# A two-layer graph network on one core: the first node layer as 12 matmuls of 32 partitions on rows turned in 32 by 32 blocks

**Trace summary.** The page is one execution under the profiler, slowest core; times in us unless marked ns, Lnnn a source line. Parts: engine busy times, 40 slices in busy tenths (PEclk is TensorE's granted clock), DMA queues, the critical chain, the costliest instruction groups (busy, mean ns, idle before and its releaser), DMA issues.

```text
span 1194.7 us, 19187 instructions
## 1 busy us (share of the span) xinstructions
PE 1039.4 (87%) x6350; PEld 796.3 (67%) x6350; DVE 820.9 (69%) x3133; ACT 666.1 (56%) x1327; POOL 643.8 (54%) x614
## 2 busy tenths in 40 slices
PE   0988888987889999999999999999788887888972
PEld 0667676766767777777777777777566665666652
DVE  3765757577766878777777787877766676666650
ACT  0455645456655566565665656566655555555650
POOL 2712323333345766767777556777533367433565
PEclk9787979789988999999999999999889898988995
DMA  5312222223234443333444334345335544453310
GB/s 143 95 55 82 84 83 83 83 83 84 85 88 124 131 117 110 106 109 104 137 151 118 107 95 124 104 121 178 112 115 141 143 125 115 120 134 86 97 53 22
DMA packets 131669, 126.75 MB, mean 106 GB/s; under 512 B 104863, under 2 KB 107889, under 8 KB 131475
## 3 DMA queue, kind: packets, MB, share of 16 engines
q1 hardware_dynamic: 112372, 96.65, 27.4%
q0 software_dynamic: 19200, 28.89, 10.2%
HBM read 76.68 MB, written 49.57 MB: 106 GB/s over the span
## 4 chain that ended last, share of the span: by engine, by line
PE 74%; ACT 15%; DVE 4%; SPq 2%; DMA 2%; issue 1%; POOL 1%; POOLq 0%; DVEq 0%
PE F L550 33%; PE N L560 23%; PE F L544 8%; PE F L553 5%; ACT z L760 4%; ACT zx L760 3%; ACT ga L724 3%; PE F L601 2%; PE F L590 2%; DMA er<-in_edge_attr 2%; ACT gb L724 1%; ACT state L724 1%; DVE st L893 1%; ACT ha L724 1%; POOL out L492 1%
## 5 line engine op out<-in xcount | busy, mean ns | idle before, releaser
L474 POOL DMA_INDIRECT G<-neigh_table,q_idx x300 | 326.5, 1088 | 188.5 <-issue 85.0
L459 POOL DMA_INDIRECT xg<-in_x,x_idx x200 | 204.2, 1021 | 252.4 <-ACT zx L760 176.0
L940 DVE TENSOR_TENSOR R<-R,N 128x480 f32<-128x480 f32 x200 | 127.5, 651 | 167.6 <-PE N L560 167.6
L760 ACT ACTIVATE z<-R,shift,rstd 128x96 f32<-128x96 f32 x500 | 198.0, 461 | 5.9 <-DVE shift L925 5.9
L724 ACT ACTIVATE ha<-F 97x640 f32<-97x640 f32 x150 | 105.0, 700 | 166.3 <-PE F L544 151.0
L893 DVE BATCH_NORM_STATS2 st<-R 128x6 f32<-128x96 f32 x1000 | 164.5, 242 | 4.0
L492 POOL DMA_INDIRECT out<-R,end_idx x100 | 110.6, 1106 | 99.8 <-DVE R L940 71.8
L544 PE MATMUL F<-ident,z 128*97 128x128 f32 x1000 | 138.8, 290 | 26.0 <-ACT z L760 18.0
L544 PEld LDWEIGHTS F<-ident,z 128*97 128x97 f32 x1000 | 124.1, 177 | 30.2 <-ACT z L760 22.2
L724 ACT ACTIVATE ga<-F 97x640 f32<-97x640 f32 x100 | 70.2, 702 | 118.3 <-PE F L544 66.0
L550 PE MATMUL F<-ha,WS 97*97 97x512 f32 (+1 forms) x400 | 131.9, 444 | 4.1 <-ACT ha L724 4.1
(11 more groups left out here) (130 smaller groups left out, 1692.0 us busy)
## 6 DMA issues: line engine op xcount, KB each, us to landing
R<-in_x SPq DMA_DIRECT2D x40, 480.0 KB, 3.7
out<-R SPq DMA_DIRECT2D x40, 480.0 KB, 2.6
neigh_table<-T SPq DMA_DIRECT2D x60, 240.0 KB, 2.5
TD<-neigh_table SPq DMA_DIRECT2D x60, 240.0 KB, 4.7
x_slots<-xg SPq DMA_DIRECT2D x20, 480.0 KB, 3.6
G<-neigh_table,q_idx POOLq DMA_INDIRECT x300, 3.0
XS<-x_slots SPq DMA_DIRECT2D x20, 240.0 KB, 2.7
R<-x_slots SPq DMA_DIRECT2D x10, 480.0 KB, 3.4
```

The lines of the kernel that those rows point to most:

```text
L459: pool.indirect_dma_start(out=xg[:, u, k, :], out_offset=None, in_=x, in_offset=bass.IndirectOffsetOnAxis(ap=x_idx[:, n * UNIT + k:n * UNI ...
L474: pool.indirect_dma_start(out=G[:, c % GB, k, :], out_offset=None, in_=table[l], in_offset=bass.IndirectOffsetOnAxis(ap=q_idx[:, c * HALF ...
L760: last = nc.scalar.activation(z[:, k, 0:H], rows, to, bias=shift[:, before % 2, col:col + 1], scale=rstd[:, before % 2, col:col + 1])
L940: nc.vector.tensor_tensor(to, rows, Nb[f"N{k}"][:, 0:HALF * H].rearrange("p (t f) -> p t f", f=H), ALU.add).then_inc(done[f"N{k}"], 1)
```

**Starting point.**

| What | Value |
| --- | --- |
| median of 3 runs | 1192.22 us |
| profiled execution, its span | 1196.47 us, 1194.7 us |
| TensorE matmul busy | 1039.4 us (87%) |
| VectorE busy | 820.9 us (69%) |
| ScalarE busy | 666.1 us (56%) |
| GpSimd busy | 643.8 us (54%) |
| mean granted TensorE clock | 0.917 |
| chain that ended last | TensorE 74%, ScalarE 15%, VectorE 4% |

**Reference program.**

```python
def sage(h):                       # three times, ReLU after the first two
    s, deg = segment_sum(h[src], dst), segment_sum(1, dst)
    return h @ W_self.T + b + (s / max(deg, 1)) @ W_neigh.T
h = relu(layernorm(x)); x = x + sage(relu(sage(relu(sage(h)))))
h = relu(layernorm(x))
msg = relu(h[src] + edge_attr @ W_edge.T + b_edge)
h = (1 + eps) * h + segment_sum(msg, dst)
x = x + relu(h @ W1.T + b1) @ W2.T + b2
```

**Patch.** The first layer of units 0 to 39 no longer goes through transposes. ScalarE normalises z1 with the ReLU; VectorE turns it in 32 by 32 blocks into z1t; twelve matmuls, each with 32 partitions of z1t and a block of the weights (kept four times in W4), write h1 into four banks. The bias is added in ScalarE's drain. The drain of h2 puts the columns back in row order. VectorE, in turn, normalises z2. The second block's transposes and its w1 layer stand earlier in TensorE's program in turns with side work. Units 40 to 49 keep the transposes.

```diff
@@ TensorE
-                if first:
+                if first and unit < PAIRS:
+                    pe.wait_ge(z1t_full, unit + 1)
+                    claim("F0", turn, "h1")
+                    claim("F1", turn, "h1")
+                    for j in range(H // 32):
+                        for i in range(4):
+                            rows = slice(32 * i, 32 * i + 32)
+                            lo = 512 * (i % 2)
+                            last = nc.tensor.matmul(F[f"F{i // 2}"][0:H, lo:lo + COLS // 2], W4[rows, j, :],
+                                                    z1t[rows, j].rearrange("p t r -> p (t r)"),
+                                                    start=j == 0, stop=j == H // 32 - 1)
+                            if j == H // 32 - 1 and i % 2:
+                                last.then_inc(full[f"F{i // 2}"], 1)
+                elif first:
                     pe.wait_ge(z1_full, unit + 1)
                     claim("F0", turn, "z1")
                     transposes("F0", z1[:, 0:HALF, :])
...
-                if first:
+                if first and unit >= PAIRS:
                     layer("F0", ha, "h1", 0)
...
+                if second:
+                    pe.wait_ge(z2_full, before + 1)
+                    claim("F2", turn, "z2")
+                    transposes("F2", z2[:, 0:HALF, :])
                 if load is not None:
                     pe.wait_ge(zx_full, 2 * load + 1)
@@ ScalarE
+            def drain_first(name, turn, to):
+
+                act.wait_ge(full[name], nth(name, turn, "h1"))
+                nc.scalar.activation(to, F[name][0:H, :].rearrange("p (b c) -> p b c", b=2)[:, :, 0:COLS // 2], ACT.Relu,
+                                     bias=bias[:]).then_inc(done[name], 1)
...
-                if first:
-                    drain("F0", turn, "z1", ha[:], K1)
-                    drain("F1", turn, "z1", hb[:], K1)
+                late = turn + 1 < UNITS
+                if first and turn < PAIRS:
+                    drain_first("F0", turn, ha[0:H])
+                    drain_first("F1", turn, hb[0:H])
@@ VectorE
-            def normalise_first(unit, u):
...
+            def turn_first(unit):
+
+                dve.wait_ge(z1_full, unit + 1)
+                nc.vector.transpose(z1t[:].rearrange("p j t r -> p t j r"),
+                                    z1[:, :, 0:H].rearrange("p t (j r) -> p t j r", r=32)).then_inc(z1t_full, 1)
...
                 if second:
                     for k in range(2):
                         add_rows(k, turn, "second", own_rows(before, k), own_rows(before, k))
+                if unit + 1 < PAIRS:
+                    dve.wait_ge(full["F1"], nth("F1", turn, "h1"))
+                    turn_first(unit + 1)
```

More of the change, by code:

```diff
@@ L92, in uses @@
     if first:
-        u["F0"] += ["z1", "h1", "h2"]
-        u["F1"] += ["z1", "h1", "h2"]
+        u["F0"] += ["h1", "h2"] if turn < PAIRS else ["z1", "h1", "h2"]
+        u["F1"] += ["h1", "h2"] if turn < PAIRS else ["z1", "h1", "h2"]
     if within(turn, LOAD) is not None:
@@ L198, in build @@
         z1 = sb("z1", [P, UNIT, K1])
+        z1t = sb("z1t", [P, H // 32, UNIT, 32])
+        W4 = sb("W4", [P, H // 32, H])
+        bias = sb("bias", [H, 1])
         z2 = sb("z2", [P, UNIT, K1])
         zx = sb("zx", [P, UNIT, K1])
-        ha = sb("ha", [K1, COLS])
-        hb = sb("hb", [K1, COLS])
+        h = sb("h", [K1, 2, COLS])
+        ha, hb = h[:, 0], h[:, 1]
+        hc = sb("hc", [K1, 2 * COLS])
+        hc_by_rows = hc[:].rearrange("p (t i r) -> p i t r", t=UNIT, r=32)
         ga = sb("ga", [K1, COLS])
@@ L231, in build @@
         z1_full = sem("z1_full")
+        z1t_full = sem("z1t_full")
         z2_full = sem("z2_full")
@@ L315, in _ @@
                 sp.dma_start(m[H:K1, 0:H], b.rearrange("(a f) -> a f", a=1)).then_inc(loaded_b, 16)
+            sp.dma_start(bias[:], b_self.rearrange("(f a) -> f a", a=1)).then_inc(loaded_b, 16)
             sp.dma_start(eps1[:], eps.rearrange("(a f) -> a f", a=1).broadcast_to([P, 1])).then_inc(loaded_b, 16)
@@ L580, in _ @@
                 .then_inc(full["N0"], 1)
+            pe.wait_ge(done["F0"], 1)
             pe.wait_ge(weights_sb, 1)
-            pe.wait_ge(loaded_b, 16 * 6)
+            pe.wait_ge(loaded_b, 16 * 7)
             pe.wait_ge(consts_dve, 3)
@@ L631, in gathered, with layer @@
                     wide("F2", WS[:], state[:, cols(c)], K1, G[:, c % GB])
-                def layer(name, h, what, k):
+                def layer(name, half, what, k):
                     claim(name, turn, what)
@@ L640, in layer @@
                         sums = TD[:, n, k]
-                    wide(name, WS[:], h[:], K1, sums)
+                    wide(name, WS[:], half, K1, sums)
                 if late is not None:
                     key_rows(turn, 1)
-                if first:
+                if first and unit < PAIRS:
[12 more added lines that the diff above has]
+                elif first:
                     pe.wait_ge(z1_full, unit + 1)
@@ L662, in _ @@
                     gathered(1)
+                if first and unit >= PAIRS:
+                    layer("F1", hb, "h1", 1)
                 if first:
-                    layer("F1", hb, "h1", 1)
                     layer("F0", ha, "h2", 0)
@@ L678, in _ @@
                 if first:
-                    for k, h in enumerate((ha, hb)):
+                    for k in range(2):
                         pe.wait_ge(done[f"F{k}"], nth(f"F{k}", turn, "h2"))
+                    for k in range(2):
                         claim(f"N{k}", turn, "first")
-                        tall(f"N{k}", h, WS[:, 0:H], H)
+                        tall(f"N{k}", hc[:, cols(k)], WS[:, 0:H], H)
+                if second:
+                    pe.wait_ge(z2_full, before + 1)
+                    claim("F2", turn, "z2")
+                    transposes("F2", z2[:, 0:HALF, :])
                 if load is not None:
@@ L689, in _ @@
                 if second:
-                    pe.wait_ge(z2_full, before + 1)
-                    claim("F2", turn, "z2")
-                    transposes("F2", z2[:, 0:HALF, :])
                     claim("F1", turn, "z2")
                     transposes("F1", z2[:, HALF:UNIT, :])
+                    w = W1S if before < PAIRS else W1
+                    for k, (name, g) in enumerate((("F2", ga), ("F1", gb))):
+                        claim(name, turn, "w1")
+                        if before >= PAIRS:
+                            pe.wait_ge(h_mixed, 2 * (before - PAIRS) + k + 1)
+                        wide(name, w[:], g[:], H)
                 if load is not None:
@@ L701, in _ @@
                 if second:
[L702 to L707, removed]
                     pe.wait_ge(done["F2"], nth("F2", turn, "w1"))
@@ L731, in _, with normalise_first, drain_second @@
             last = nc.scalar.activation(W1S[0:H, :], F["F0"][0:H, 3 * H:4 * H], ACT.Copy)
+            for j in range(H // 32):
+                for i in range(4):
+                    last = nc.scalar.activation(W4[32 * i:32 * i + 32, j, :], F["F0"][32 * j:32 * j + 32, 0:H], ACT.Copy)
             last.then_inc(done["F0"], 1)
+            def normalise_first(unit, u, tiles):
+                for k in tiles:
+                    col = UNIT + k
+                    last = nc.scalar.activation(z1[:, k, 0:H], own_rows(unit)[:, k, :], ACT.Relu,
+                                                bias=shift[:, u, col:col + 1], scale=rstd[:, u, col:col + 1])
+                    if k == UNIT - 1:
+                        last.then_inc(z1_full, 1)
+            def drain_first(name, turn, to):
+                act.wait_ge(full[name], nth(name, turn, "h1"))
+                nc.scalar.activation(to, F[name][0:H, :].rearrange("p (b c) -> p b c", b=2)[:, :, 0:COLS // 2], ACT.Relu,
+                                     bias=bias[:]).then_inc(done[name], 1)
+            def drain_second(turn, k):
+                if turn >= PAIRS:
+                    drain(f"F{k}", turn, "h2", hc[:, cols(k)], K1)
+                    return
+                act.wait_ge(full[f"F{k}"], nth(f"F{k}", turn, "h2"))
+                nc.scalar.activation(hc_by_rows[:, 2 * k:2 * k + 2],
+                                     F[f"F{k}"][0:K1, 0:COLS].rearrange("p (i t r) -> p i t r", i=2, r=32), ACT.Relu)\
+                    .then_inc(done[f"F{k}"], 1)
+            act.wait_ge(consts_dve, 2)
+            act.wait_ge(loaded_b, 16 * 7)
+            act.wait_ge(shift_ready, 1)
+            normalise_first(0, 0, range(UNIT))
+            act.wait_ge(shift_ready, 2)
             for turn in range(TURNS):
@@ L743, in _ @@
                     tiles += [("side", k) for k in range(HALF)]
-                if second:
-                    tiles += [("z2", k) for k in range(UNIT)]
+                if turn + 1 < UNITS:
+                    tiles += [("z1", k) for k in range(UNIT)]
                 if side:
@@ L752, in normalise @@
```

(85 more changed lines are left out.)

**Predicted.** The prediction took TensorE to bound the kernel where the change acts. A 3.5 us wait less a 1.0 us gain, some 24 times, adds 60 us, the other 15 turns about nothing: 1255 us, range 1185 to 1335.

**Outcome.** The kernel now needs 8.2% more time.

The kernel after takes 1291.45 us (median of 4 runs, 1279.13 to 1297.14) against 1192.91 us before (median of 4 runs, one more than in the table of the kernel before), a ratio of 1.0821 with a 95% interval of 1.0737 to 1.0905. Its profiled execution has a span of 1290.7 us.

The account below looks back on a forecast made before the run.

Parts of the forecast that it names:

- a pause of about 3.5 us: Start of a middle turn: z1t is ready near 640.8 us, about 3.5 us after TensorE could start, with nothing to fill that.
- an estimate of 1.3: VectorE's block turn, behind the second-block adds: 1.3 us for its 960 elements, twice the 480-element add.
- the pauses may cost granted clock: TensorE's clock: pauses may also lower it, as the less busy early stretch shows 0.87; no time was given.
- 2.5 were predicted: Each middle turn: the 3.5 us wait less TensorE's 1.0 us gain makes it grow by 2.5 us.
- in place of 60: All middle turns together: growth of 2.5 us some 24 times, 60 us.
- 2.2 us for them: Twelve matmuls on TensorE: 2.2 us, near overlap; 6.5 us one after another, 1.6 us if four groups run fully at once.
- a gain of 1 us: TensorE per unit: 3.24 us of transposes and wide layers removed, 2.2 us of matmuls added, a gain of about 1 us.
- wait and gain about cancel: The other 15 turns: they wait for ScalarE late already, so VectorE has caught up; the new wait and TensorE's gain about cancel.

**Why the total was right and two of its terms were not.**

**The main cause.** The kernel is 98.5 us slower because VectorE's block turn (the instruction that turns the next unit's rows into z1t) stands last in VectorE's turn, behind the statistics, the moments and the adds of the second block, and TensorE's next turn begins with matmuls that wait for it. With the block turn moved ahead of the statistics, and nothing else changed, the kernel took 1143.6 us in place of 1291.45: the place costs 148 us. The prediction had this step, and its size: it said a pause of about 3.5 us in each middle turn, one of the 25 without search, loads or edge messages. TensorE's idle time there is 3.20 us, and the block turn takes 1.17 us against an estimate of 1.3.

**The clock, named but not priced.** The prediction said that the pauses may cost granted clock and gave that no term. The runs give it one. A middle turn takes 18.87 us with no pause, 22.14 us when TensorE waits as long but does 2.7 us of multiplications meanwhile whose result nobody reads, and 23.8 us with a bare pause. So the pause itself costs 22.14 - 18.87 = 3.27 us and the half clock behind it another 1.66 us. Filling the pause, from unit 12 on, took the whole kernel from 1291.45 to 1228.4 us, so some 63 us are clock. Hence a middle turn grew by 3.27 + 1.66 - 0.20 = 4.7 us (the 0.20 is what the twelve matmuls gain, see below) where 2.5 were predicted, and the 25 of them, a few of which grew by 5 to 8 us, by 127.7 us together in place of 60.

**The twelve matmuls.** The prediction took 2.2 us for them and a gain of 1 us. At full clock they take 1.80 us: twelve times 320 columns would be an estimated 6.5 us one after another at the rate of the wide layers (1.08 us for 640 columns), so the four groups of partitions do run nearly at once. The Trainium skill, "TensorEngine Tiling (Array Packing)", section "Tiling Modes", says that different tiles of the array, of 32 rows each for one, can load weights and multiply in parallel; the trace agrees, with 1.80 us against 6.5. Behind the pause, though, they are busy for 2.80 and 3.53 us in two neighbouring turns, about as much as the 3.24 us of transposes and wide layers that they replaced, and the gain was gone. And without the pause a middle turn falls by only 0.2 us below the 19.07 of the transposes, not by 3.24 - 1.80 = 1.44: both halves of h1 now stand ahead of the two multiplications of gathered rows, and between these TensorE waits 0.88 us for ScalarE's drain of the first, which one half of h1 had covered. Putting one half of h2 there ended that wait, the turn fell to 18.32 us, and a wait of 0.29 us for VectorE's scan came in its stead. The kernel as a whole then took 1130.6 us, no less than the 1130.9 us with the old transposes and the rest of the change.

**The step that failed: "wait and gain about cancel" in the other turns.** The prediction took it that VectorE has caught up in the 15 other turns, which wait for ScalarE late in the turn, and put their change at nothing. VectorE has not quite caught up:

```profile
PE F L662 <- DVE z1t L1000: 14.1, 10, 2.7
```

That is TensorE's wait for the block turn from 73 to 310 us of the kernel after, 1.4 us per early turn. This part alone was small: with the transposes put back for every unit and the rest of the change kept, the ten early turns take 225 us, against 236 with the twelve matmuls, so wait and gain leave a loss of 11 us. But both are far less than the 293 us before. With the order of the second block put back as well the early turns take 296 us and the kernel 1192 us, against 1131. So the order is what gained, 61 us: in the old one TensorE waited in these turns for ScalarE's zx (the loaded rows of the side work, up to 2.7 us) and gb (the second half of the second block's rows, up to 1.5 us), and worked at a lower clock, 0.83 of full speed in such a stretch against 1.00. How much of it is the waits and how much the clock, no run separates. The order of the second block was in the diff, and the prediction gave it no term. The start and the late turns lost 25.4 us, which the prediction put at nothing too; with the block turn ahead of the statistics they are back within about 2 us of the kernel before, so this loss is its place again.

**The total.** In steps that were each run: the swap of the two normalisations changes nothing clear of noise (1192 us with it, 1189 us without), the new order takes the kernel to 1131 us, the twelve matmuls with the block turn placed early to 1144 us, and the block turn at the end to 1291 us. The forecast was 62 us more than before, and 98.5 were measured. It is luck that the total lay this near: two missing terms, the order (-61 us) and the clock (63 us), are of one size and opposite sign. By groups of turns, the forecast was 68 us too low in the middle ones (127.7 against 60), 57 us too high in the early ones and 25 us too low in the start and the late ones, 36 us together. The way by twelve matmuls did not pay even without the pause: 1144 us is 13 us more than with the transposes, because the middle turns win 9 us (454.6 against 463.3) and the early ones lose 24 (249.1 against 225.1), at a granted clock of 0.91 against 0.99 from 110 to 360 us; why it is lower there stays open. The interplay of the old order with the twelve matmuls was not run.

**What to carry to other kernels.**

When work is moved from a full engine to one with idle time, look at where in that engine's program it lands and what waits for it: here the same 1.17 us in each of 40 turns cost the kernel 148 us more at the end of VectorE's turn than ahead of the statistics. Price a new pause of TensorE twice, by its length and by the clock of the work behind it, and price each move of order in a diff by the waits in the rows that it can end. A gain in busy time is worth only what is left after the drains and scans that the removed work had covered.

**What the runs showed of the hardware that was not expected.**

- Behind pauses of 3.20 us, one per turn, TensorE worked at the lower of its two levels (1.2 of 2.4 GHz). In the middle turn that begins at 645.25 us the granted clock (the third number from the end) was 0.50 while the twelve matmuls ran, 3.46 us to the next group's start where they take 1.80 at full clock, and the 1.07 us pair of wide passes behind them took 1.71; from 652 us on it was 1.00. With the pause filled it was 1.00 from 360 to 820 us.

```profile
645.20:648.70 3.50, 3.45 (x24) 1.60 (x24) 2.37 (x10) 0.00 (x0) 0.00 (x0) 0.50 0.86 301
652.00:658.00 6.00, 5.93 (x36) 4.32 (x37) 3.72 (x3) 3.97 (x10) 4.78 (x5) 1.00 0.14 35
```

- The clock also fell without such a pause. In the kernel with the block turn ahead of the statistics, TensorE waited 0.77 and 0.88 us within 3 us, and then worked from 268 to 282 us, busy all the time, at a granted clock of 0.50; that turn took 30 us where its neighbours took 24 or 25. Why it fell there is open. Two rows of the timeline and one of the windows:

```profile
264.41 1.34 PE L599 MATMUL F<-rows_f,ident 100*100 100x128 f32 x10 [0.77 <-DVE hits L1017]
266.63 2.48 PE L610 MATMUL F<-dkeys,beyond 100*128 100x129 f32 x10 [0.88 <-ACT beyond L837]
268.00:282.00 14.00, 14.00 (x56) 11.73 (x55) 5.71 (x20) 5.34 (x14) 2.38 (x2) 0.50 0.22 64
```

- The block turn of 128x960 f32 takes 1.17 us in every one of 40 cases (1167 to 1172 ns).
